# A one-core vision tower (attention, state-space block, routed experts): zero-weight products, routing, injects and expert weights rearranged

## The edit

- `FILLERS` is empty: TensorE's products with the matrix of zeros are not issued.
- Scores are issued earlier within their slots; the maxima start one slot earlier and stand behind that slot's scan and inject; the turned scores and values follow one slot earlier.
- An inject covers two slots in one instruction of 1,024 columns, and the last states of two slots are kept by one instruction. The product that spreads B comes one slot earlier.
- Routing is spread over VectorE, GpSimd and ScalarE, with fewer steps.
- VectorE multiplies the experts' activations by the weights straight from PSUM; ScalarE's copies to SBUF and GpSimd's products go.
- The first layer norm is done eight or nine slots later, the softplus steps on GpSimd are moved by up to two slots, the two rope sums stand in two slots, and the three columns of history are copied by ScalarE instead of VectorE.

```diff
-AT = {"S": [9, 11, 13, 15], "max": [10 + _w for _w in range(NW)],
-      "T": [19, 20, 22, 23, 25, 26, 28, 29], "P": [21, 21, 24, 24, 27, 27, 30, 30]}
...
-FILLERS = {7: 4, 8: 5, 11: 5, 16: 1, 23: 6, 24: 1, 25: 1, 26: 5, 27: 2, 30: 1}
+AT = {"S": [9, 11, 13, 15], "max": [9 + _w for _w in range(NW)],
+      "T": [18, 19, 21, 22, 24, 25, 27, 28], "P": [20, 20, 23, 23, 26, 26, 29, 29]}
...
+FILLERS = {}
...
+SOFT = (12, 15, 16, 17, 18, 19, 20, 21)
...
-        route_dve = sig("route_dve", 25)
-        route_act = sig("route_act", 2)
-        weighed = sig("weighed", 2 * EP)
+        route_dve = sig("route_dve", 12)
+        route_pool = sig("route_pool", 10)
+        route_act = sig("route_act", 4)
...
-                    pe.wait_ge(injected.sem, injected.at(k, NU * h))
+                    pe.wait_ge(injected.sem, injected.at(k, NU // 2 * h))
                 pe.matmul(b_ps[:, :], col("wb"), xz[:, q, h, :], start=True, stop=True).then_inc(b_full.sem, 1)
...
-                if s == 18:
+                if s in AT["S"]:
+                    scores(k, 2 * AT["S"].index(s))
+                if s == 17:
...
-                if s in AT["S"]:
-                    scores(k, 2 * AT["S"].index(s))
...
-                    pe.wait_ge(route_dve.sem, route_dve.at(k, 25))
+                    pe.wait_ge(route_pool.sem, route_pool.at(k, 10))
...
-                for e, slot in enumerate((27, 29, 31)):
+                for e, slot in enumerate((26, 28, 30)):
...
-                pe.wait_ge(weighed.sem, weighed.at(k, 2 * e + 2))
+                pe.wait_ge(W[f"wb_{EP + e}"].drained, W[f"wb_{EP + e}"].empty(k))
...
-                    if has(c) and n == 14:
+                    if has(c) and n == 13:
                         spread_b(c, odd, 1)
-                    if has(c + 1) and n == 30:
+                    if has(c + 1) and n == 29:
                         spread_b(c + 1, 1 - odd, 0)
...
-                if n == 14:
+                if n == 23:
...
-                if n == 17:
+                if n == 25:
...
-                if n == 20:
+                if n == 28:
...
+                if n == 1:
+                    if past(k - 1):
+                        act.wait_ge(Bk["z1"].filled, Bk["z1"].full(k - 1))
+                        act.wait_ge(Bk["n1"].drained, Bk["n1"].empty(k - 1))
+                    act.activation(xnT[:, 0:3], xnT[:, CH:CH + 3], ACT.Copy, scale=col("keep", k, k + 1))\
+                       .then_inc(tail_kept.sem, 1)
...
-                if n == 15:
-                    act.wait_ge(route_dve.sem, route_dve.at(k, 3))
+                if n == 16:
+                    act.wait_ge(route_pool.sem, route_pool.at(k, 1))
                     act.activation(rt[:, 2, :, :], rt[:, 1, :, :], ACT.Exp).then_inc(route_act.sem, 1)
-                if n == 18:
-                    act.wait_ge(route_dve.sem, route_dve.at(k, 14))
+                    act.activation(rt[:, 3, :, :], rt[:, 1, :, :], ACT.Relu, scale=1e34, bias=1.0).then_inc(route_act.sem, 1)
+                if n == 19:
+                    act.wait_ge(route_pool.sem, route_pool.at(k, 5))
+                    act.activation(rt[:, 13, :, :], rt[:, 8, :, :], ACT.Relu, scale=1e38, bias=1.0).then_inc(route_act.sem, 1)
+                    act.wait_ge(route_dve.sem, route_dve.at(k, 7))
                     act.activation(st_f[:, 14, :], st_f[:, 13, :], ACT.Exp).then_inc(route_act.sem, 1)
-                if 24 <= n < 24 + 2 * EP:
-                    i = n - 24
-                    use = W[f"wb_{PAIRED[i]}"]
-                    act.wait_ge(use.filled, use.full(k))
-                    if i > 1 or past(k - 1):
-                        act.wait_ge(weighed.sem, weighed.at(k, i - 1))
-                    copy(wb[:, i % 2, :], use.bank[:, :]).then_inc(use.drained, 1)
...
             def feed(k, n):
+
                 h = n // NU
-                dve.wait_ge(xd_in[n % 8].sem, xd_in[n % 8].at(k, 16 * (n // 8) + 16))
+                for i in (n, n + 1):
+                    dve.wait_ge(xd_in[i % 8].sem, xd_in[i % 8].at(k, 16 * (i // 8) + 16))
                 if n % NU == 0:
                     dve.wait_ge(b_full.sem, b_full.at(k, h + 1))
-                dve.tensor_tensor(xd[:, n % 8, :], xd[:, n % 8, :], b_ps[:, :], ALU.mult).then_inc(injected.sem, 1)
+                pair = xd[:, n % 8:n % 8 + 2, :]
+                dve.tensor_tensor(pair, pair, b_ps[:, :].unsqueeze(1).to_broadcast([128, 2, BAND]), ALU.mult)\
+                   .then_inc(injected.sem, 1)
 
             def scan(k, n):
                 g = group(n)
-                dve.wait_ge(injected.sem, injected.at(k, n + 1))
+                dve.wait_ge(injected.sem, injected.at(k, n // 2 + 1))
                 dve.wait_ge(decayed.sem, decayed.at(k, n + 1))
                 if n > 3 or past(k - 1):
                     dve.wait_ge(weighted.sem, weighted.at(k, n - 3))
-                    dve.wait_ge(stated.sem, stated.at(k, n - 3))
+                    dve.wait_ge(stated.sem, stated.at(k, (n - 4) // 2 + 1))
                 dve.tensor_tensor_scan(hs[:, n % 4, :], decay_ps[n % 2][:, :], xd[:, n % 8, :],
...
-                if n == 12:
+                if n == 20:
...
-                if n == 16:
+                if n == 24:
...
-                if n == 1:
-                    if past(k - 1):
-                        dve.wait_ge(Bk["z1"].filled, Bk["z1"].full(k - 1))
-                    dve.tensor_scalar(xnT[:, 0:3], xnT[:, CH:CH + 3], col("keep")[:, bass.ds(k, 1)], None, ALU.mult)\
-                       .then_inc(tail_kept.sem, 1)
...
-                if 15 <= n < 20:
+                if 15 <= n < 22:
                     route(k, n)
+                if 24 <= n < 24 + 2 * EP:
+                    j = PAIRED[n - 24]
+                    use, made = W[f"wb_{j}"], G[f"h2_{j - EP}"] if j >= EP else F[f"h2_{j}"]
+                    dve.wait_ge(made.drained, made.empty(k))
+                    dve.wait_ge(use.filled, use.full(k))
+                    dve.tensor_tensor(ew[:, j, :], ew[:, j, :], use.bank[:, :], ALU.mult).then_inc(use.drained, 1)
                 if n == SLOTS + 3:
...
                     use = F["lg"]
                     dve.wait_ge(use.filled, use.full(k))
-                    dve.tensor_tensor(rt[:, 0, :, :], use.bank[:, 0:NW * E].rearrange("p (w e) -> p w e", w=NW), rb2, ALU.add)\
-                       .then_inc(use.drained, 1)
+                    dve.tensor_tensor(rt[:, 0, :, :], use.bank[:, 0:NW * E].rearrange("p (w e) -> p w e", w=NW),
+                                      col("rb2").unsqueeze(1).to_broadcast([128, NW, E]), ALU.add).then_inc(use.drained, 1)
                     dve.wait_ge(F["lg"].drained, F["lg"].empty(k))
                     dve.tensor_reduce(st[:, 10, :], rt[:, 0, :, :], X_AXIS, ALU.max).then_inc(done.sem, 1)
-                    dve.wait_ge(done.sem, done.at(k, 1))
-                    dve.tensor_tensor(rt[:, 1, :, :], rt[:, 0, :, :], wide_of(10), ALU.subtract).then_inc(done.sem, 1)
-                    dve.memset(rt[:, 12, :, :], 0.0).then_inc(done.sem, 1)
+                if n == 17:
+                    dve.wait_ge(route_pool.sem, route_pool.at(k, 2))
+                    dve.tensor_reduce(st[:, 16, :], rt[:, 4, :, :], X_AXIS, ALU.max).then_inc(done.sem, 1)
+                    dve.tensor_reduce(st[:, 11, :], rt[:, 2, :, :], X_AXIS, ALU.add).then_inc(done.sem, 1)
+                    dve.wait_ge(done.sem, done.at(k, 2))
+                    dve.tensor_tensor(rt[:, 5, :, :], rt[:, 4, :, :], wide_of(16), ALU.is_equal).then_inc(done.sem, 1)
                     dve.wait_ge(done.sem, done.at(k, 3))
-                if n == 16:
-                    dve.wait_ge(route_act.sem, route_act.at(k, 1))
-                    dve.tensor_reduce(st[:, 11, :], rt[:, 2, :, :], X_AXIS, ALU.add).then_inc(done.sem, 1)
-                    dve.wait_ge(done.sem, done.at(k, 4))
                     dve.reciprocal(st[:, 12, :], st[:, 11, :]).then_inc(done.sem, 1)
-                    dve.wait_ge(done.sem, done.at(k, 5))
-                    dve.tensor_tensor(rt[:, 3, :, :], rt[:, 2, :, :], wide_of(12), ALU.mult).then_inc(done.sem, 1)
+                if n == 18:
+                    dve.wait_ge(route_pool.sem, route_pool.at(k, 4))
+                    dve.tensor_reduce(st[:, 17, :], rt[:, 7, :, :], X_AXIS, ALU.max).then_inc(done.sem, 1)
                     dve.wait_ge(done.sem, done.at(k, 6))
-                    dve.tensor_reduce(st[:, 16, :], rt[:, 3, :, :], X_AXIS, ALU.max).then_inc(done.sem, 1)
-                    dve.wait_ge(done.sem, done.at(k, 7))
-                    dve.tensor_tensor(rt[:, 4, :, :], rt[:, 3, :, :], wide_of(16), ALU.is_equal).then_inc(done.sem, 1)
+                    dve.scalar_tensor_tensor(out=st[:, 13, :], in0=st[:, 17, :], scalar=-1.0, in1=st[:, 12, :],
+                                             op0=ALU.add, op1=ALU.mult).then_inc(done.sem, 1)
+                if n == 20:
+                    dve.wait_ge(route_act.sem, route_act.at(k, 4))
```

(159 more changed lines are left out.)

## The program it belongs to

```python
h = tok(x)                                 # window attention: 8x8 windows, 8 heads of 8, rope, projection
h = h + mamba(layernorm(h))                # state-space block, below
h = h + experts(layernorm(h))              # top 2 of 6 experts, below

# mamba: 128 channels, 16 states each, scanned along 4096 positions of each of 4 images
dA   = exp(delta[..., None] * A)
x_db = (x_branch * delta)[..., None] * B_t[:, :, None, :]
h_t  = dA_t * h + x_db_t;   y_t = sum_n h_t * c_t
y    = (y + x_branch * D) * silu(z);       return y @ out_proj_w.T + residual

# experts
expert_logits = softmax(relu(f @ router_w1 + b1) @ router_w2 + b2)
top_w, top_i  = top_k(expert_logits, 2);   routing_weights = softmax(top_w)
h2 = relu(relu(f @ w1 + b1) @ w2 + b2);    out = sum over the two of weight * (h2 @ w3 + b3)
```

## The kernel as it stood

| | before |
|---|---|
| median of three runs | 1894.16 us (1891.58 to 1894.5) |
| profiled execution: own time; span | 1909.17 us; 1907.4 us |
| mean granted TensorE clock, share of full | 0.792 |
| PE (TensorE matmuls) busy | 1406.5 us, 74%, 8,708 instructions |
| DVE (VectorE) busy | 1355.3 us, 71%, 1,835 |
| POOL (GpSimd) busy | 1210.2 us, 63%, 1,667 |
| ACT (ScalarE) busy | 1036.6 us, 54%, 1,909 |
| DMA moved over the span | 303.86 MB, 159 GB/s on average |

### One profiled run, no edit

The page is one execution under the profiler, slowest core; times in us unless marked ns, Lnnn a source line. Parts: engine busy times, 40 slices in busy tenths (PEclk is TensorE's granted clock), DMA queues, the critical chain, the costliest instruction groups (busy, mean ns, idle before and its releaser), DMA issues. The chain is left out here.

```text
span 1907.4 us, 27554 instructions
## 1 busy us (share of the span) xinstructions
PE 1406.5 (74%) x8708; PEld 642.9 (34%) x8708; DVE 1355.3 (71%) x1835; ACT 1036.6 (54%) x1909; POOL 1210.2 (63%) x1667
## 2 busy tenths in 40 slices
PE   3775768786969778686968778686968778676565
PEld 1552424151524324152524324252523424121211
DVE  1112787868688787868788777878787787978941
ACT  2224646565655646565655646565565656565432
POOL 2113586767676675766777675767776676877651
PEclk9857978797968879696878878697877778687765
DMA  2003685666667575766756575676756476777820
GB/s 64 3 12 89 164 248 143 200 177 168 189 163 188 135 208 152 192 179 164 195 155 188 138 207 163 174 188 174 190 155 184 137 207 168 198 201 213 220 72 6
DMA packets 215209, 303.86 MB, mean 159 GB/s; under 512 B 79436, under 2 KB 79640, under 8 KB 214936
## 3 DMA queue, kind: packets, MB, share of 16 engines
q1 hardware_dynamic: 215064, 302.10, 57.5%
HBM read 274.75 MB, written 20.97 MB: 155 GB/s over the span
## 5 line engine op out<-in xcount | busy, mean ns | idle before, releaser
L1285 POOL TENSOR_TENSOR hc<-hs,c_rep 128x512 f32<-128x512 f32 x512 | 651.8, 1273 | 380.8 <-DVE hs L1035 380.5
L1035 DVE TENSOR_TENSOR_SCAN hs<-bank,state,xd 128x512 f32<-128x512 f32 x512 | 651.5, 1276 | 56.9 <-issue 49.5
L787 ACT ACTIVATE bank<-dl,a_neg 128x512 f32<-128x512 f32 x512 | 351.5, 688 | 377.3 <-DVE hs L1035 371.1
L1026 DVE TENSOR_TENSOR xd<-xd,bank 128x512 f32<-128x512 f32 x512 | 337.4, 664 | 62.8 <-PE bank L433 62.8
L553 PE MATMUL bank<-q_diag,k_heads 128*128 128x128 f32 x1024 | 199.6, 320 | 6.5 <-ACT top_row L780 5.0
L553 PEld LDWEIGHTS bank<-q_diag,k_heads 128*128 128x128 f32 x1024 | 171.7, 207 | 62.3 <-issue 52.3
L448 PE MATMUL bank<-hc,wts 128*32 128x512 f32 x1024 | 182.6, 774 | 4.6 <-POOL hc L1285 4.1
L714 PE MATMUL bank<-e,wts 64*64 64x512 f32 x384 | 85.6, 975 | 125.9 <-ACT e L967 125.9
L1055 DVE TENSOR_REDUCE neg_max<-bank 128x8 f32<-128x512 f32 x128 | 87.0, 688 | 106.9 <-PE bank L541 106.2
L438 PE MATMUL bank<-top_sel,zeros 128*128 128x512 bf16 x496 | 154.1, 427 | 0.0
L541 PE MATMUL bank<-k_heads,q_diag 64*64 64x512 f32 x512 | 91.2, 789 | 79.5 <-DVE neg_max L1055 47.4
(11 more groups left out here) (175 smaller groups left out, 2500.6 us busy)
## 6 DMA issues: line engine op xcount, KB each, us to landing
xd<-xdel_rows SPq DMA_DIRECT2D x512, 256.0 KB, 4.1
dl<-delta_rows SPq DMA_DIRECT2D x512, 256.0 KB, 3.8
delta_rows<-delta SPq DMA_DIRECT2D x16, 512.0 KB, 6.8
xdel_rows<-xdel SPq DMA_DIRECT2D x16, 512.0 KB, 3.7
xin<-in_x_dram SPq DMA_DIRECT2D x32, 128.0 KB, 2.5
q_diag<-rot SPq DMA_DIRECT2D x64, 64.0 KB
out_dram<-res SPq DMA_DIRECT2D x256, 16.0 KB
k_heads<-rot SPq DMA_DIRECT2D x128, 16.0 KB
```

The source lines that it names most:

```text
L787: act.activation(decay_ps[n % 2][:, :], dl[:, n % 4, :], ACT.Exp, scale=a_neg[:, g:g + 1])\
L1026: dve.tensor_tensor(xd[:, n % 8, :], xd[:, n % 8, :], b_ps[:, :], ALU.mult).then_inc(injected.sem, 1)
L1035: dve.tensor_tensor_scan(hs[:, n % 4, :], decay_ps[n % 2][:, :], xd[:, n % 8, :], state[:, g:g + 1], ALU.mult, ALU.add).then_inc(scanned.s ...
L1285: pool.tensor_tensor(hc[:, n % 8, :], hs[:, n % 4, :], c_rep[:, BAND * h:BAND * h + BAND], ALU.mult)\
```

## Measured

Change in run time: -7.6%.

The changed kernel takes 1749.95 us (median of four runs, 1747.91 to 1752.51) beside 1892.87 us before; the ratio is 0.9245, with a 95% interval of 0.9226 to 0.9264. That is 143 us less.

A forecast was written before the change was run, and what follows sets the result against it. No engine was taken as full; VectorE sets the pace in most slots, held up where TensorE's in-order work comes late. 1894 - 80 (VectorE's work) - 50 (waits for TensorE) + 20 (clock) = 1784 us, range 1700 to 1880 us.

The forecast's parts named there:

- Work of VectorE: Routing leaves VectorE (7 us a chunk), paired injects and history copy save 2, experts' products cost 4: about 80 us in all.
- nearly all of it lies on the path: Claim that nearly all of VectorE's balance, about 5 us a chunk and 80 us in all, shortens the kernel's time.
- TensorE's lateness: VectorE's waits before maxima (106.2 us) and reciprocals (170.2 us) come from late TensorE; a fifth, 50 us, goes.
- The 50 us: Saving from VectorE's waits before maxima and reciprocals, by dropping TensorE's products of zeros and issuing scores and values earlier.
- The clock: TensorE with less to do may be granted a lower clock: 20 us taken back.
- the slow case: Without zeros the mean grant falls from 0.79 to 0.65; the remaining 1252 us of matmuls take 1522 us.
- The slower end by way of the clock: Lower grant on TensorE ends the kernel near 1930 us; chance of any slowdown over 0.2% was 0.13.
- What the forecast counted only as a cost: Six expert products moving from GpSimd to VectorE, at 0.66 us each: 4 us a chunk more for VectorE.

## Looking back

### Why the forecast came near, and which steps of it failed

The forecast was 1784 us (1700 to 1880), from 80 us saved by less work of VectorE on the path, 50 us by waits for TensorE that shrink when its products of zeros go, and 20 us lost again to a lower clock. The kernel took 1749.95 us, 34 us less. The sum came out near in part by luck: steps that gave too much (the routing, the zeros) and parts that were given too little (the values' place, the experts' products) made up for each other.

**The main cause.** No single part holds the 143 us; the largest that could be tied to one wait is the place of the attention's values, one slot earlier. With the turned scores and values alone put back by a slot, the changed kernel takes 1819.5 us, 70 us more, and VectorE's wait before the reciprocals goes from 53 to 154 us (170 in the kernel before). The reason is in ScalarE's order: in the later slot the copies of the last values stand behind a table load, a Silu over 2,048 columns and a second table load (1.28 + 1.91 + 1.28 us), in the earlier one ahead of them. VectorE, which works strictly in order, stood still meanwhile, and with it the scans: 7.7 us in a round of the kernel before, 5.3 of them after TensorE had the values ready. Part of the block remains: a decay still stands behind it, and a later scan now waits 3.9 us a round for that. The Trainium skill, ScalarE: Activation LUTs, "What ACT_TABLE_LOAD costs", gives about 1283 ns for a load and about 1380 ns for a drain with it. The trace agrees on the load, and shows no gap for a drain: each load starts within 0.02 us of the end of what stands before it, and the Silu within 0.02 us of the load's end.

The values' place does not carry the gain alone. Put on the kernel before together with the experts' products on VectorE, and nothing else of the change, it ends the same wait, and the two bring 39 us of the 143 (1857.62 us); the rest needs the other parts beside them. Of the 6.3 us by which the stretch of the routing and the maxima became shorter in each round, undoing the routing returns 1.8 us, and the other 4.5 us were not tied to a part.

**Work of VectorE: mechanism right, size right, but not all on the path.** Taking the routing off VectorE was to save 7 us a chunk; its operations on VectorE fell from 184.5 to 62.8 us, 7.6 us a chunk. The experts' products were put at 4 us a chunk and cost 65.2 us in 16 chunks. The busy time fell by 100 us against 80 forecast. The step that failed is "nearly all of it lies on the path": with the old routing put back, VectorE is busy 93.8 us longer, and the kernel takes only 31.8 us more (1781.77 us). The rest had been traded for waits, 44.3 us of them a new one for GpSimd's share of the routing. With injects and kept states one slot at a time again the kernel takes 19.5 us more (1769.43 us), for 31.7 us of VectorE's busy time.

**TensorE's lateness: failed.** The zeros were taken to delay VectorE, in its waits before the maxima and the reciprocals. Left out of the kernel before, with nothing else changed, they bring nothing measurable (ratio 0.9984, interval 0.9965 to 1.0003), and both waits stay, 170.2 and 102.0 us. TensorE then had the values ready 0.5 us sooner in a round, and ScalarE copied them no sooner. Of the waits that the forecast took a fifth of, 62.7 us before the reciprocals lay before the first scan. The 50 us did come, and more (70 us by undoing), but from the values' place, which the forecast named second. The reciprocals' wait named ScalarE's copies as its releaser; the forecast read it through to TensorE, where it should have looked at what ScalarE did just before.

**The clock: present, but worth less than the 20 us.** With the zeros alone left out of the kernel before, the mean grant falls from 0.792 to 0.751, not to the 0.65 of the slow case, and 90 of their 154 us return as longer matmuls (TensorE's busy time falls by 64 us). In the changed kernel it is 0.820 all the same. With the zeros put back there it is 0.866 and the time 1746.24 us, 4 us less than without (some 9 us by the ratios to the kernel before, 0.9198 and 0.9245). The slower end by way of the clock did not come.

**What the forecast counted only as a cost.** The move of the experts' products from GpSimd to VectorE brings time: put back, the changed kernel takes 1822.91 us, 73 us more. GpSimd then has no idle time for some 24 us of a round (978.95 to 1002.6 us in the one looked at), scans wait 62.9 us for the states that it keeps, and the gating of y waits 59.8 us for TensorE's sums over what it multiplies by C. The change had moved a layer norm into just those slots of GpSimd, so this price seems to belong to the new arrangement; that is read from the trace, and no run tested it. The norm's own move brings nothing (1745.44 us with it undone). What the products' move is worth by itself on the kernel before was not measured; together with the values' earlier place it brings 39 us there (1857.62 us).

### What to carry to other kernels

When a wait names a releaser, look at what that engine did in the microseconds before the release: a long block in its order (here two table loads around a Silu) can be passed by moving one instruction a slot, though what still stands behind the block waits in its turn. An engine's busy time that is saved in a stretch full of waits comes back only in part, here a third; and an operation moved to the busier engine can still pay, if it frees an in-order engine on which every later slot depends. Put parts back one at a time, and expect the prices not to add up.

### What the runs showed of the hardware

496 matmuls by zeros, 154 us of TensorE's time, cost the kernel before nothing that can be measured, and the changed kernel was 4 us faster with them: with them the mean granted clock was 0.792 instead of 0.751 in one kernel and 0.866 instead of 0.820 in the other, and the other matmuls of the kernel before took 1252 instead of 1342 us. Small operations of one shape, 128 x 48 elements, took VectorE between 0.21 and 1.05 us in the kernel before (one and the same form of product 0.21 us at one place and 1.00 us at another), and GpSimd 0.27 to 0.29 us in the changed one; what makes VectorE's differ was not tried. A table load of ScalarE took 1.28 us each time, with no more than 0.02 us of idle time ahead of it.
